# A two-layer mixture-of-experts kernel rebuilt with all experts resident in SBUF and token-major x

## The chip, the cores and the metric

The program runs on one core of one Trainium2 chip. The metric is the device time of one execution in microseconds (us). Several engines run in parallel from queues of their own and wait for one another on semaphores: TensorE (PE, with its weight loads as PEld), VectorE (DVE), ScalarE (ACT), GpSimd (POOL) and SyncE (SP), which here only issues DMA transfers.

## What is computed

x has 2 batches of 1024 tokens of 128 channels. Two layers follow one another; in each an attention and a mixture-of-experts feed-forward are added to x through a gate per channel, each behind a layer norm with a scale and a shift per channel (the modulation).

```python
def _L0_ffn_ref(x, Wr, br, W1, b1, W2, b2):
    ...
        topw, topi = jax.lax.top_k(probs, K)
    ...
        for e in range(E):
            h = jax.nn.gelu(xf @ W1[e] + b1[e], approximate=False)
            out = out + gates[:, e:e + 1] * (h @ W2[e] + b2[e])
...
            mw, mk, mv, mr, mg = mix
            xw = x + xx * (time_maa_w + mw)
            xk = x + xx * (time_maa_k + mk)
    ...
            r = xr @ Wr.T
            k = xk @ Wk.T
    ...
            def step(S, inp):
                r_t, k_t, v_t, d_t = inp
                kv = k_t[..., :, None] * v_t[..., None, :]
                y = jnp.einsum('bhk,bhkj->bhj', r_t, S + u[None, :, :, None] * kv)
                S = d_t[..., None] * S + kv
```

Attention 0 is a recurrence per channel (a running maximum, exponents, two running sums). FFN0 has 8 experts of 128 x 512 x 128, two of them for each token, with GELU and biases. Attention 1 mixes each token with the one before it (xx is their difference) by five learned mixes, projects them to r, k, v, g and a decay, and runs a recurrence of an 8 x 8 state per head; a norm per head, a gate and an output product follow. FFN1 is as FFN0, with SiLU and without biases.

## The kernel before

All five queues are written by hand. A generator for each piece of work yields its steps; on each engine a string in `ORDER` merges the streams: a is batch 0 from end to end, b is batch 1 up to attention 1's state loop, c and d are the two halves of batch 1 after it, f and s are the first and second products of the expert blocks, t the turning of their rows, h and w their hidden layer and copy on ACT, p and g POOL's scatter and gather, w, l and y on SP the weights, the rows in and the rows out.

**Expert work** is done in five groups: g0 and g1 are FFN0 of batch 0 and 1 (23 blocks each), g2 is FFN1 of batch 0 (23), g3 and g4 are FFN1 of batch 1's halves (15 each), 99 blocks of 128 row slots. DVE's routing (`route`) finds each token's two experts and slots. POOL scatters the normed tokens into the slots of `xg_rows` in HBM (L491, 128 rows each, "puts"). SP loads four blocks of rows at a time (L422) and, for each block, reads the block's expert number into a register (L406/L407) and loads that expert's 512 KB of weights from HBM into one of five buffers, `w_ring` (L408). PE turns the rows (L866), makes the first product (L886, 8 records to a block, since each 128-column product shows as two) and, after ACT's GELU (L640, four pieces with the block's bias `b1q`) or SiLU (L644), the second (L899). ACT copies the result to `ys` (L652), SP stores it in `y_rows` (L431), and when a whole group is stored POOL gathers each token's two rows (L506, "gets"). PE adds them up with the gates on a diagonal (L927), and DVE adds the sum to x (L1287).

**Layer norm** with x channel-major (channels on partitions): PE subtracts the mean by a product (L754), ACT squares and copies (L547, L549), PE sums the squares and spreads the root (L762, L770), DVE takes the root on 128 x 4 or 128 x 8 tiles (L1111 to L1118) and makes H (L1134, L1136).

**Attention 1's projections** (`attn1_proj`, L966 on PE): thirteen jobs over two 512-column blocks of each batch. A mix M of one of w, k, v, r, g is a product that DVE turns into the mixed input: L1314 forms (mix + constant) * xx, and L1317 adds h. A projection of it follows on PE. **The state loop** of batch 0 has 8 steps of 1024 columns, that of batch 1 has 8 steps for each of two halves: SP spreads V (through `v_rows`), POOL multiplies K and V (L520), DVE scans (L1350) and multiplies with r (L1359), PE sums the heads (L987).

## Time and profile before

| | |
|---|---|
| timed runs | 572.13, 577.52 and 575.51 us, median 575.51 |
| the profiled execution | span 644.2 us from its first to its last instruction; no other time of it is listed |
| mean granted PE clock in it | 0.842 of full speed |
| busy in it | PE 468.5 us, DVE 273.1, ACT 210.2, POOL 179.8 |
| HBM | 94.15 MB moved, mean 146 GB/s |

The profiled execution is 69 us longer than the median of the timed ones, so a place in the trace cannot be read as a place in a timed run without saying what is in that difference. Names such as PP (all of PSUM) and arena (a large shared buffer) stand for many pieces of work; the line tells which.

### The profile page before, as it was taken

The numbers are of one execution on the slowest core, as the hardware profiler recorded it, in microseconds if no ns is written. First come the engines' busy times: TensorE is split into PE (matmuls) and PEld (weight loads), VectorE is DVE, ScalarE is ACT, GpSimd is POOL, SyncE is SP. The second block draws the span as 40 slices with busy tenths as digits, with TensorE's granted clock in tenths as the row PEclk, the third lists the DMA queues.
The fourth block names the chain that finished last, engine by engine and source line by source line (L and its number), as shares of the span: only waits on it lengthen the run. The fifth ranks groups of instructions, "written<-read, shape, count | busy, mean of one in ns | idle before, by whom it ended". The sixth has DMA issues, their size and how long they took to land.

```text
span 644.2 us, 8035 instructions
## 1 busy us (share of the span) xinstructions
PE 468.5 (73%) x2601; PEld 358.5 (56%) x2601; DVE 273.1 (42%) x545; ACT 210.2 (33%) x491; POOL 179.8 (28%) x166
## 2 busy tenths in 40 slices
PE   6964625997355699989675888687898976479662
PEld 4631514997354585548243652245786866478662
DVE  1589883203000026369935468688664331001010
ACT  3276301574232244554110224212333332133320
POOL 2000065006307100143770007624204036401313
PEclk9976757799587799989895878689899898598985
DMA  8800042497484443657210006438766574397631
GB/s 300 314 1 0 0 185 68 127 312 222 134 237 132 143 130 111 175 136 215 55 50 8 0 2 232 143 102 233 212 205 181 182 208 147 96 280 227 185 112 45
DMA packets 54072, 94.15 MB, mean 146 GB/s; under 512 B 7336, under 2 KB 33552, under 8 KB 53648
## 3 DMA queue, kind: packets, MB, share of 16 engines
q1 hardware_dynamic: 49936, 85.26, 43.0%
q0 software_dynamic: 4096, 8.40, 4.1%
q8 instruction: 21, 0.34, 0.2%
q14 instruction: 19, 0.16, 0.1%
HBM read 74.36 MB, written 19.27 MB: 145 GB/s over the span
## 4 chain that ended last, share of the span: by engine, by line
PE 52%; DVE 21%; another core or an unknown queue 11%; DMA 6%; issue 4%; ACT 3%; SPq 1%; POOL 1%; POOLq 0%; DVEq 0%; ACTq 0%
PE PP L899 12%; PE PP L886 11%; PE PP L966 6%; DVE arena L1350 5%; PE PP L770 3%; PE PP L762 3%; DVE arena L1359 3%; PE PP L927 2%; PE PP L754 2%; DMA xg<-xg_rows 2%; PE PP L987 2%; DMA w_ring<-experts_dram 2%; PE PP L866 2%; PE PP L786 2%
## 5 line engine op out<-in xcount | busy, mean ns | idle before, releaser
L899 PE MATMUL PP<-w_ring,hid 128*128 128x128 f32 x792 | 113.8, 295 | 52.7 <-ACT hid L640 26.7
L899 PEld LDWEIGHTS PP<-w_ring,hid 128*128 128x128 f32 x792 | 104.0, 205 | 67.3 <-issue 64.6
L491 POOL DMA_INDIRECT xg_rows<-htok,row_of x64 | 70.4, 1100 | 205.3 <-DVE row_of L1250 187.3
L886 PE MATMUL PP<-xs,w_ring 128*128 128x128 f32 x792 | 108.9, 291 | 2.4 <-issue 1.6
L886 PEld LDWEIGHTS PP<-xs,w_ring 128*128 128x128 f32 x792 | 103.4, 207 | 10.3 <-issue 9.1
L506 POOL DMA_INDIRECT yt<-y_rows,row_of x64 | 65.7, 1027 | 122.8 <-DMA y_rows<-ys 103.9
L1287 DVE SCALAR_TENSOR_TENSOR x<-PP,gate,x 128x512 f32<-128x512 f32 x8 | 6.0, 750 | 174.9 <-PE PP L927 166.6
L520 POOL TENSOR_TENSOR arena<-arena 128x512 f32<-128x512 f32 (+1 forms) x24 | 39.9, 1676 | 126.6 <-DMA arena<-v_rows 123.0
L640 ACT ACTIVATE hid<-PP,b1q 128x128 f32<-128x128 f32 x184 | 51.2, 376 | 38.3 <-PE PP L886 20.5
L652 ACT ACTIVATE ys<-PP 128x128 f32<-128x128 f32 x99 | 28.0, 284 | 89.5 <-PE PP L899 71.6
L644 ACT ACTIVATE hid<-PP 128x512 f32<-128x512 f32 x53 | 31.7, 598 | 67.3 <-PE PP L886 43.9
L987 PE MATMUL PP<-arena,headsum 128*128 128x512 f32 x64 | 35.5, 661 | 14.5 <-DVE arena L1359 14.4
L1350 DVE TENSOR_TENSOR_SCAN arena<-arena 128x1024 f32<-128x1024 f32 (+1 forms) x16 | 34.7, 2171 | 2.0 <-POOL arena L520 1.4
L770 PE MATMUL PP<-ident,ln_rs 128*128 128x128 f32 x128 | 24.8, 374 | 11.2 <-DVE ln_rs L1118 11.2
L927 PE MATMUL PP<-dg,yt 128*128 128x128 f32 x128 | 21.0, 307 | 14.1 <-DMA yt<-y_rows,row_of 14.1
L770 PEld LDWEIGHTS PP<-ident,ln_rs 128*128 128x128 f32 x128 | 23.4, 281 | 12.9 <-DVE ln_rs L1118 12.4
L966 PE MATMUL PP<-arena,wproj 128*128 128x512 f32 x32 | 21.9, 800 | 9.5 <-DVE arena L1317 8.7
L927 PEld LDWEIGHTS PP<-dg,yt 128*128 128x128 f32 x128 | 17.4, 208 | 16.2 <-issue 14.2
L1359 DVE TENSOR_TENSOR arena<-arena 128x512 f32<-128x512 f32 (+1 forms) x24 | 24.3, 1011 | 3.9 <-PE PP L987 3.4
L987 PEld LDWEIGHTS PP<-arena,headsum 128*128 128x128 f32 x64 | 11.1, 202 | 26.5 <-DVE arena L1359 21.7
L547 ACT ACTIVATE arena<-PP 128x512 f32<-128x512 f32 x16 | 9.6, 598 | 49.2 <-PE PP L754 49.2
L1314 DVE SCALAR_TENSOR_TENSOR arena<-PP,cols,arena 128x512 f32<-128x512 f32 x20 | 14.9, 746 | 24.8 <-PE PP L966 21.4
(173 smaller groups left out, 590.6 us busy)
## 6 DMA issues: line engine op xcount, KB each, us to landing
w_ring<-experts_dram SPq DMA_DIRECT2D x99, 512.0 KB
y_rows<-ys SPq DMA_DIRECT2D x99, 64.0 KB
xg<-xg_rows SPq DMA_DIRECT2D x21, 256.0 KB
xg_rows<-arena SPq DMA_DIRECT2D x3, 1472.0 KB, 9.4
arena<-v_rows SPq DMA_DIRECT2D x8, 512.0 KB
arena<-v_rows SPq DMA_DIRECT2D x16, 256.0 KB
xg_rows<-arena SPq DMA_DIRECT2D x2, 960.0 KB, 14.5
x<-x_t_dram SPq DMA_DIRECT2D x4, 256.0 KB, 5.0
```

Source lines behind the costliest of these rows:

```text
L491: pool.indirect_dma_start(xg_rows[g], bass.IndirectOffsetOnAxis(row_of[:, g, k, t:t + 1], 0), htok[:, t, :], None, bounds_check=NQ[g] * P - 1,
L506: pool.indirect_dma_start(yt[:, k, t, :], None, y_rows[g], bass.IndirectOffsetOnAxis(row_of[:, g, k, t:t + 1], 0)).then_inc(s_got[t // TPB ...
L520: pool.tensor_tensor(vs[m % VS][:, 0:width], A["K"][:, at0:at0 + width], vs[m % VS][:, 0:width], ALU.mult).then_inc(s_kv[b], 1)
L640: act.activation(hid[:, n % HID, part], PP[:, n % 2, part], ACT.Gelu, bias=b1q[:, g % 2, q, c:c + 1]).then_inc(s_hid, 1)
L770: last = pe.matmul(ln_bank(l, b, i)[:, n * P:(n + 1) * P], ln_rs[:, b, 1, i, n:n + 1].broadcast_to([P, P]), ident[:], start=True, stop=True)
L886: last = pe.matmul(PP[:, n % 2, c * P:(c + 1) * P], w_ring[:, n % WR, c * P:(c + 1) * P], xs[:, m % 2, o:o + P], start=True, stop=True)
L899: last = pe.matmul(second_bank(n), hid[:, n % HID, c * P:(c + 1) * P], w_ring[:, n % WR, FH + c * P:FH + (c + 1) * P], start=(c == 0), sto ...
L927: last = pe.matmul(rest[:, n * P:(n + 1) * P], yt[:, r, t, :], dg[:, r, t, :], start=(F == 1 and r == 0), stop=(r == TOPK - 1))
L966: pe.matmul(job_bank(b, idx, i)[0:rows_], lhs, blk(src, i), start=True, stop=True).then_inc(s_mx[b], 1)
L987: last = pe.matmul(sums(b, i), headsum[:, j, :], blk(prod[n % 2], k), start=(j == 0), stop=(j == HK - 1), skip_group_check=True)
L1350: link(dve.tensor_tensor_scan(S[:, 1:width + 1], A["dec"][:, span], vs[m % VS][:, 0:width], start, ALU.mult, ALU.add))
L1359: link_prod(b, j, n, part, dve.tensor_tensor(prod[n % 2][:, 0:width], A["R"][:, span], S[:, 0:width], ALU.mult))
```

## The change

x is kept token-major (tokens on partitions). The layer norm takes its statistics on DVE (L1175, L1179), makes the normed tokens z there (L1191), and PE turns them back (L837), with scale and shift by ACT (L606). The eight experts of a layer lie in `wres` in SBUF, loaded once for each layer by eight DMAs of 512 KB. The first eight blocks of a group belong to experts 0 to 7 in turn and read `wres` in place; the others (15, 15, 15, 7 and 7 in the five groups, 59 of the 99) are "dynamic": DVE reads the block's expert into a register and copies that expert's 128 x 1028 numbers from `wres` into one of three `stage` buffers, once the block three before it has left it (`staged`). A row of payload is now 130 wide: z, the token's destination row, and its gate. ACT scales a block's result by the gate as it copies it, and POOL scatters it to its destination in `y_rows` (L566, "sends", one for each block); SP loads those rows with plain DMAs, two for each 512 tokens (L477), and DVE adds them up. POOL's gets, the diagonal gates and PE's sums over them are gone, and so is POOL's share of the state loop: the K times V product is DVE's (L1444). In attention 1's projections DVE no longer adds h: PE makes a second product of the same weights with h into the same PSUM bank (L1009), ahead of that with the mixed part (L1010). The bonus term is added in PSUM too. Each batch has two PSUM banks of its own, and an expert block has one of three. The order strings are all new.

```diff
-    xg_rows = [nc.dram_tensor(f"xg_rows{g}", (NQ[g] * P, P), F32, kind="Internal").ap() for g in range(NG)]
-    y_rows = [nc.dram_tensor(f"y_rows{g}", (NQ[g] * P, P), F32, kind="Internal").ap() for g in range(NG)]
+    xg_rows = [nc.dram_tensor(f"xg_rows{g}", (NQ[g] * P, ROW), F32, kind="Internal").ap() for g in range(NG)]
+    y_rows = [[nc.dram_tensor(f"y_rows{F}{b}", (TOPK * T, P), F32, kind="Internal").ap() for b in range(NB)] for F in range(2)]
...
-        x = sb("x", [P, N])
...
-        w_ring = sb("w_ring", [P, WR, 2 * FH])
-        xg = sb("xg", [P, XG, UNIT, P])
+        wres = sb("wres", [P, NE, WE])
+        stage = sb("stage", [P, WS, WE])
+        xg = sb("xg", [P, XG, UNIT, ROW])
...
+        def dynamic_block(d):
+
+            g = max(k for k in range(NG) if D0[k] <= d)
+            return Q0[g] + NE + d - D0[g]
...
+        def weights_of(g, q):
+
+            if q < NE:
+                return wres[:, q, :]
+            return stage[:, (D0[g] + q - NE) % WS, :]
...
             def weights():
-                for g in range(NG):
-                    for q in range(NQ[g]):
-                        n = Q0[g] + q
-                        yield
-                        if q == 0:
-                            sp.wait_ge(s_expert, g + 1)
-                        if n >= WR:
-                            sp.wait_ge(s_p2, n - WR + 1)
-                        e = sp.value_load(expert[0:1, g, q:q + 1], min_val=0, max_val=2 * NE - 1)
-                        sp.dma_start(w_ring[:, n % WR, :], wp_d[bass.ds(e, 1)].rearrange("o p n -> p (o n)")).then_inc(s_w[n % WR], 16)
+
+                for e in range(NE):
+                    yield
+                    if e == 0:
+                        sp.wait_ge(s_stage, D0[NB])
+                        sp.wait_ge(s_p2, Q0[NB - 1] + NE)
+                    sp.dma_start(wres[:, e, 0:2 * FH], wp_d[NE + e]).then_inc(s_res[e], 16)
...
                 for g in range(NG):
-                    for q in range(NQ[g]):
-                        n = Q0[g] + q
-                        yield
-                        sp.wait_ge(s_ys, n + 1)
-                        sp.dma_start(y_rows[g][q * P:(q + 1) * P, :], ys[:, n % YR, :]).then_inc(s_yst[n % YR], 16)
...
+                    F, b, blocks_ = GROUPS[g]
+                    for i in blocks_:
+                        for k, name in enumerate(("K", "R")):
+                            yield
...
+                            row0 = k * T + i * BLK
+                            sp.dma_start(tiles(blk(A1[b][name], i)),
+                                         y_rows[F][b][row0:row0 + BLK, :].rearrange("(t p) d -> p t d", p=P)).then_inc(s_y[b][i], 16)
...
+
+            def sends():
 
                 for g in range(NG):
-                    for t in range(GT[g]):
...
-                            pool.indirect_dma_start(yt[:, k, t, :], None, y_rows[g],
-                                                    bass.IndirectOffsetOnAxis(row_of[:, g, k, t:t + 1], 0)).then_inc(s_got[t // TPB], 16)
...
-                            yield
-                            pool.wait_ge(*read_count(b, job("k"), part[-1]))
-                            pool.wait_ge(s_vs[m % VS], 16 * (m // VS + 1))
-                            pool.tensor_tensor(vs[m % VS][:, 0:width], A["K"][:, at0:at0 + width], vs[m % VS][:, 0:width],
-                                               ALU.mult).then_inc(s_kv[b], 1)
...
+                    F, b, _ = GROUPS[g]
+                    for q in range(NQ[g]):
+                        n = Q0[g] + q
+                        m = U0[g] + q // UNIT
+                        yield
+                        pool.wait_ge(s_ys, n + 1)
+                        pool.indirect_dma_start(y_rows[F][b], bass.IndirectOffsetOnAxis(xg[:, m % XG, q % UNIT, C_IDX:C_IDX + 1].bitcast(I32), 0),
+                                                ys[:, n % YR, :], None, bounds_check=TOPK * T - 1, oob_is_err=False).then_inc(s_sc[n % YR], 16)
...
-                    act.activation(ys[:, n % YR, :], second_bank(n), ACT.Copy).then_inc(s_ys, 1)
...
+                        act.wait_ge(s_p2, n + 1)
+                        if n >= YR:
+                            act.wait_ge(s_sc[n % YR], 16 * (n // YR))
+                        act.activation(ys[:, n % YR, :], expert_bank(n)[:, 0:P], ACT.Copy,
+                                       scale=xg[:, m % XG, q % UNIT, C_GATE:C_GATE + 1]).then_inc(s_ys, 1)
...
+                        if q < NE:
+                            pe.wait_ge(s_res[q], 16 * (GROUPS[g][0] + 1))
+                        else:
+                            pe.wait_ge(s_stage, D0[g] + q - NE + 1)
...
                         else:
-                            f = MORDER.index(name)
-                            pe.wait_ge(s_xf[b], BPB * f + i + 1)
+                            f, mixed = MORDER.index(name), True
+                            pe.wait_ge(s_mxd[b], BPB * f + i + 1)
                             lhs, src = wproj[:, {"k": 0, "v": 1, "r": 2, "g": 3}[name], :], xf[f % 2]
-                        pe.matmul(job_bank(b, idx, i)[0:rows_], lhs, blk(src, i), start=True, stop=True).then_inc(s_mx[b], 1)
+
+                        if mixed:
+                            pe.matmul(own_bank(b, i)[0:rows_], lhs, h_blk(b, i), start=True, stop=False)
+                        pe.matmul(own_bank(b, i)[0:rows_], lhs, blk(src, i), start=not mixed, stop=True).then_inc(s_mx[b], 1)
...
+                    for n in range(TPB):
...
+                        ins = dve.bn_stats(stats[:, b, i, n, :], x[:, b, TPB * i + n, :])
...
+                    for n in range(TPB):
+                        ins = dve.bn_aggr(mean_var[:, b, i, n, :], stats[:, b, i, n, :])
...
+                    for n in range(TPB):
+                        ins = dve.tensor_scalar(htok[:, b, TPB * i + n, 0:P], x[:, b, TPB * i + n, :], mean_var[:, b, i, n, 0:1],
+                                                ln_rs[:, b, 1, i, n:n + 1], ALU.subtract, ALU.mult)
...
+            def staged():
+                for g in range(NG):
+                    for q in range(ND[g]):
+                        d = D0[g] + q
+                        yield
+                        if q == 0:
+                            dve.wait_ge(*lane(s_expert, g))
...
+                        if d >= WS:
+                            dve.wait_ge(s_p2, dynamic_block(d - WS) + 1)
+                        e = dve.value_load(expert[0:1, g, q:q + 1], min_val=0, max_val=NE - 1)
+                        dve.tensor_copy(stage[:, d % WS, :], wres[:, bass.ds(e, 1), :].rearrange("p o n -> p (o n)")).then_inc(s_stage, 1)
...
-                        dve.scalar_tensor_tensor(at, job_bank(b, idx, i), col(C_MAA + 1 + MIXES.index(name)), blk(xx, i), ALU.add,
+                        dve.scalar_tensor_tensor(at, own_bank(b, i), col(C_MAA + 1 + MIXES.index(name)), blk(xx, i), ALU.add,
                                                  ALU.mult).then_inc(s_mxd[b], 1)
-                        dve.wait_ge(*read_count(b, idx, i))
-                        dve.tensor_tensor(at, at, h_blk(b, i), ALU.add).then_inc(s_xf[b], 1)
...
+                    link(dve.tensor_tensor(v[:, 1:width + 1], A["K"][:, span], v[:, 1:width + 1], ALU.mult))
...
-                    link(dve.tensor_tensor_scan(S[:, 1:width + 1], A["dec"][:, span], vs[m % VS][:, 0:width], start, ALU.mult, ALU.add))
+                    link(dve.tensor_tensor_scan(v[:, 1:width + 1], A["dec"][:, span], v[:, 1:width + 1], start, ALU.mult, ALU.add))
```

On SP, in FFN0's group g0, the rows before stand for the loading of weights and the storing of results; ISA rows belong to the register.

```order
L407 TENSOR_LOAD expert [waits second_products]
L407 ISA x2
L408 ISA
L408 DMA w_ring<-experts_dram 128x1024
L431 DMA y_rows<-ys 128x128 [waits rows_copied] x2
L422 DMA xg<-xg_rows 128x3x128 [waits rows_turned]
L407 TENSOR_LOAD expert [waits second_products]
L407 ISA x2
```

In the program after, SP has none of these in FFN0, and the register read stands on DVE, ahead of a copy into `stage`; here on DVE in the same group, around the addition of attention 0's result to x (gate_rows is the gate by rows).

```order
L1346 TENSOR_LOAD expert [waits second_products]
L1346 ISA x2
L1347 ISA
L1347 COPY stage<-wres 128x1028
L1346 TENSOR_LOAD expert [waits second_products]
L1346 ISA x2
L1347 ISA
L1347 COPY stage<-wres 128x1028
L1363 TENSOR_TENSOR arena<-PP,gate_rows 128x512 [waits bank_filled01,gate_rows_copied,bank_filled00,bank_filled10]
L1364 TENSOR_TENSOR x<-x,arena 128x512 [waits dve_chain]
L1363 TENSOR_TENSOR arena<-PP,gate_rows 128x512 [waits bank_filled01,bank_filled00,gate_rows_copied,bank_filled11,dve_chain]
L1364 TENSOR_TENSOR x<-x,arena 128x512 [waits dve_chain]
```

SP's transfers of weights have become register reads and copies in DVE's queue, each of which waits for a second product three dynamic blocks back and holds up what stands behind it.

On PE, batch 0's projections in attention 1 before (arena is the mixed input, w_ring marks expert blocks of g1 in between):

```order
L966 MATMUL PP<-arena,wproj 128x512 [waits attn1_mix_ready0,attn1_dve_read0] x2
L966 MATMUL PP<-arena,maaw 128x512 [waits attn1_act_read0] x2
L966 MATMUL PP<-arena,tdw 64x512 [waits attn1_mix_ready0,attn1_dve_read0]
L886 MATMUL PP<-xs,w_ring 128x128 [waits hidden,rows_turned_copied,expert_loaded0]
L886 MATMUL PP<-xs,w_ring 128x128 x3
L966 MATMUL PP<-arena,tdw 64x512 [waits attn1_mix_ready0,attn1_dve_read0]
L966 MATMUL PP<-arena,wproj 128x512 [waits attn1_mix_ready0,attn1_act_read0]
L899 MATMUL PP<-w_ring,hid 128x128 [waits hidden,rows_copied]
L899 MATMUL PP<-w_ring,hid 128x128 [waits hidden] x3
L966 MATMUL PP<-arena,wproj 128x512 [waits attn1_mix_ready0,attn1_act_read0]
```

And after, with H as the second product's input:

```order
L1010 MATMUL PP<-arena,maaw 128x512 [waits attn1_act_read0,attn1_dve_read0] x2
L1009 MATMUL PP<-H,wproj 128x512 [waits attn1_dve_read0]
L1010 MATMUL PP<-arena,wproj 128x512
L1009 MATMUL PP<-H,wproj 128x512 [waits attn1_dve_read0]
L1010 MATMUL PP<-arena,wproj 128x512
L1010 MATMUL PP<-arena,maaw 128x512 [waits attn1_act_read0] x2
L1009 MATMUL PP<-H,tdw 64x512 [waits attn1_dve_read0]
L1010 MATMUL PP<-arena,tdw 64x512
L1009 MATMUL PP<-H,tdw 64x512 [waits attn1_dve_read0]
L1010 MATMUL PP<-arena,tdw 64x512
```

The expert blocks have left this stretch (all but three second products of g1 stand ahead of its first product), and each projection is now two products, of which the first waits for DVE's reading of the mix and no longer for the mix with h added.

On POOL, behind the scatter of batch 1's tokens into their slots in FFN0, before (gets of g0, then the state loop's products):

```order
L491 DMA xg_rows<-htok,row_of 2944x128 x7
L506 DMA yt<-y_rows,row_of 128x128 [waits rows_stored3,rows_stored4,rows_stored2,rows_stored5,rows_stored1,rows_stored0]
L506 DMA yt<-y_rows,row_of 128x128 x15
L520 TENSOR_TENSOR arena<-arena 128x1024 [waits attn1_v_spread0,attn1_act_read0]
```

And after, where sends (rows from ys to y_rows) alternate with the puts of g1:

```order
L553 DMA xg_rows<-arena,row_of 2944x130 x2
L566 DMA y_rows<-ys,xg 2048x128 [waits rows_copied]
L553 DMA xg_rows<-arena,row_of 2944x130
L566 DMA y_rows<-ys,xg 2048x128 [waits rows_copied]
L553 DMA xg_rows<-arena,row_of 2944x130 [waits bank_read11]
L553 DMA xg_rows<-arena,row_of 2944x130
L566 DMA y_rows<-ys,xg 2048x128 [waits rows_copied] x2
L553 DMA xg_rows<-arena,row_of 2944x130
```

A block's result now goes out by POOL behind the block, and no longer waits in HBM for the whole group.

## Rows read from the trace of the kernel before

**Rows 1.** Stretch, its us, PE, PEld, DVE, ACT, POOL busy, clock, DMA share, GB/s.

```profile
0.00:118.00 118.00, 72.39 (x274) 49.79 (x274) 75.73 (x172) 42.02 (x52) 24.02 (x30) 0.78 0.33 122
118.00:236.00 118.00, 82.52 (x606) 77.28 (x605) 8.28 (x26) 50.62 (x174) 31.50 (x32) 0.83 0.63 190
236.00:326.00 90.00, 78.42 (x365) 47.43 (x365) 63.77 (x64) 37.63 (x99) 28.79 (x14) 0.96 0.46 129
326.00:427.00 101.00, 76.01 (x258) 43.58 (x258) 58.52 (x126) 21.18 (x36) 32.66 (x31) 0.76 0.22 71
427.00:645.00 218.00, 159.17 (x1103) 140.38 (x1101) 66.77 (x160) 58.80 (x131) 62.80 (x60) 0.87 0.59 177
```

**Rows 2.** The chain of waits by line: 118 to 236, 326 to 427, 427 to 645 us.

```profile
by line: another core or an unknown queue 24.6%; PE PP L899 21.6%; PE PP L886 19.0%; DMA w_ring<-experts_dram 8.8%; DMA xg<-xg_rows 4.2%; PE PP L927 3.8%; PE PP L866 3.7%; ACT hid L640 3.3%; PE PP L925 2.7%; issue 2.3%; PE PP L850 1.6%; SPq
...
by line: PE PP L966 18.0%; another core or an unknown queue 10.9%; issue 7.8%; DVE arena L1317 6.7%; PE PP L770 5.4%; PE PP L987 4.7%; PE PP L1014 3.7%; DVE arena L1314 3.6%; PE PP L754 3.6%; PE PP L819 3.5%; PE PP L762 3.4%; PE PP L1021 2.
...
by line: PE PP L899 20.8%; PE PP L886 20.0%; another core or an unknown queue 12.7%; issue 4.0%; PE PP L927 3.4%; DMA xg<-xg_rows 3.2%; PE PP L987 3.1%; DMA arena<-v_rows 3.0%; POOL yt L506 2.6%; DVE arena L1350 2.6%; ACT hid L644 2.2%; DVE
```

**Rows 3.** POOL, ACT and SP at 543 to 547 us, timeline: start, us, instruction.

```profile
543.70 0.97 POOL L491 DMA_INDIRECT xg_rows<-htok,row_of  x1 [0.30 <-issue]
544.63 0.28 ACT L652 ACTIVATE ys<-PP 128x128 f32<-128x128 f32 x1 [3.98 <-remote]
...
546.02 0.32 SPq L408 DMA_DIRECT2D w_ring<-experts_dram  x1
```

**Rows 4.** GELU, a group of the page: busy, mean ns, idle before.

```profile
L640 ACT ACTIVATE hid<-PP,b1q 128x128 f32<-128x128 f32 x184 | 51.2, 376 | 38.3 <-PE PP L886 20.5
```

**Rows 5.** Three windows among expert blocks, columns as in Rows 1.

```profile
123.00:144.00 21.00, 20.23 (x176) 19.85 (x176) 0.00 (x0) 15.18 (x56) 0.00 (x0) 1.00 0.87 282
160.00:180.00 20.00, 8.49 (x50) 8.53 (x51) 0.00 (x0) 5.96 (x21) 6.80 (x7) 0.66 0.47 142
480.00:500.00 20.00, 15.86 (x105) 12.36 (x103) 10.53 (x35) 6.96 (x15) 8.02 (x8) 0.96 0.63 195
```

**Rows 6.** Expert products in the chain from 427 us: start, us, what.

```profile
558.79 2.05 PE PP L899 x8
560.84 3.00 PE PP L886 x16
```

**Rows 7.** DVE, groups by form: busy us, mean ns, idle before.

```profile
L1317 DVE TENSOR_TENSOR arena<-arena,H 128x512 f32<-128x512 f32 x20 | 20.7, 1037 | 0.7
...
L1136 DVE TENSOR_SCALAR H<-arena,mod 128x512 f32<-128x512 f32 x16 | 7.8, 489 | 0.6
...
L1114 DVE TENSOR_TENSOR ln_rs<-ln_rs 128x8 f32<-128x8 f32 x21 | 3.5, 166 | 0.7
```

**Rows 8.** POOL, groups by form, columns as in Rows 7.

```profile
L491 POOL DMA_INDIRECT xg_rows<-htok,row_of x64 | 70.4, 1100 | 205.3 <-DVE row_of L1250 187.3 <-issue 18.0
...
L520 POOL TENSOR_TENSOR arena<-arena 128x1024 f32<-128x1024 f32 x8 | 20.1, 2517 | 83.2 <-DMA arena<-v_rows 80.0 <-DMA y_rows<-ys 3.1
```

**Rows 9.** POOL and DVE in the state loop, 319 to 323 us, timeline.

```profile
320.13 1.95 POOL L506 DMA_INDIRECT yt<-y_rows,row_of  x1 [0.30 <-issue]
...
319.03 2.29 DVE L1350 TENSOR_TENSOR_SCAN arena<-arena 128x1024 f32<-128x1024 f32 x1
321.36 1.23 DVE L1359 TENSOR_TENSOR arena<-arena 128x1024 f32<-128x1024 f32 x1
```

**Rows 10.** First and last of batch 0's sixteen puts in FFN0, timeline.

```profile
83.97 2.08 POOL L491 DMA_INDIRECT xg_rows<-htok,row_of  x1 [79.60 <-DVE row_of L1250]
...
107.80 0.97 POOL L491 DMA_INDIRECT xg_rows<-htok,row_of  x1 [0.30 <-issue]
```

**Rows 11.** Batch 1's projections in the chain from 326 us, the longest piece.

```profile
389.67 12.06 PE PP L966 x22
```

**Rows 12.** The copy of the last block, timeline.

```profile
622.68 0.28 ACT L652 ACTIVATE ys<-PP 128x128 f32<-128x128 f32 x1 [0.79 <-PE PP L899]
```

998 lines of the change are left out of this document (519 added, 479 removed), and 28 rows, old and new, of the table ORDER.

## The prediction

> **What bounds the kernel now.** I first read the busy time by stretch [rows 1]. Up to 118 us lies attention 0, from 118 mostly expert blocks of FFN0, from 236 batch 0's projections and state loop, from 326 the way to FFN1, and from 427 FFN1 with batch 1's state loop. PE is the busiest engine everywhere but in the first stretch, and its clock is full only where expert blocks run without gaps (1.00 from 123 to 144 us [rows 5]); DVE works 8.3 of 118 us in the second stretch.
>
> Then the chain of waits by line [rows 2]. Its piece "another core or an unknown queue" is 24.6% of 118 us (29.0), 10.9% of 101 (11.0) and 12.7% of 218 (27.7), in all 67.7 us. At such a place POOL runs an indirect DMA, and the signal of a second product reaches ACT 3.98 us late [rows 3]. The span less these pieces is 644.2 - 67.7 = 576.5 us, and the median of the timed runs is 575.51. So I take the late signals as belonging to the profiled execution, and sum in a frame without them, where before is 576.5: 118, 89, 90, 90 and 190 us for the five stretches. A timed run is then that sum, with nothing added.
>
> What is left in the chain: in FFN0 the products (L899 and L886, 40.6%), the weights' DMA 8.8%, the rows' DMA 4.2%, gate sums and biases (L927, L925) 6.5%; in FFN1 the same in smaller shares.
>
> **Up to the first expert block.** Two layer norms lie on this way. In the third stretch such a norm has L770, L754 and L762 in the chain with 5.4 + 3.6 + 3.4 = 12.4% of 101, or 12.5 us [rows 2], partly at a low clock. The new one has 8 statistics, 8 aggregations, 8 normings of a 128-wide tile and 8 turnings: 24 small DVE operations at 0.17 to 0.25 us (0.166 for a 128x8 one [rows 7]), some 5 us, and turnings of 2. I take 5 us saved in each norm, 10 in all. The 16 puts take 24 us before [rows 10] and stay. First block at 118 - 10 = 108 us. Bounds: 0 and -16.
>
> **FFN0.** At full clock 176 PE records fill a window of 21 us [rows 5]; with 16 for a block's products and one for its turning that is 10.4 blocks, 2.03 us each. ACT needs four GELUs of 0.376 [rows 4] and a copy of 0.28 [rows 3], 1.8 us, and stays beside it. A static block is then 2.05 us, with no weights to wait for. A dynamic block needs a register read and a copy on DVE. The read: a signal that let ACT start at 544.63 let SP issue its transfer at 546.02, 1.39 us later [rows 3], most of it reading the expert's number into a register. The copy of 128 x 1028: a 128x512 operation takes 489 ns [rows 7], a 128x8 one 166, so twice 0.323 and 0.17 make 0.82; a 1024-wide one with two inputs takes 1.23 [rows 9]. Together 2.2 to 2.6; were the read as short as a small operation it would be 1.0, and with another third of a microsecond for the wait on the ring 3.0. The copies can run three blocks ahead but stand in DVE's queue with the routing of batch 1, so I take 2.4 us for a dynamic block, near 2.25 plus a little. Sum: 16 x 2.05 + 30 x 2.4 + 3 for the first rows = 108, to 216 us. All 46 blocks run before attention 1 here; before, g1's were spread over batch 0's projections, and much of the second and third stretch was shared.
>
> POOL in this time has 46 sends and 16 puts. At 1.10 and 0.30 for issue [rows 3, 8] that is 87 us of 108, beside the blocks. **One rule speaks against it.** The rows show an indirect DMA that overlaps DVE's two-input product taking 1.95 us, where the mean of such puts is 1.10 [rows 8, 9]. The Trainium skill, page "SBUF — State Buffer", section "SBUF: two separate sides", says that an fp32 `tensor_copy` from SBUF to SBUF locks GpSimd out of the port that it shares with VectorE, so that it cannot write the descriptors of its DMAs; it gives some 620 ns alone and 3100 ns beside such a copy. This case's trace has no such copy, and agrees in direction with 1.95; by 3.1 us for each of 62 transfers FFN0 would last 192 us. The sum here goes by the rows; the mechanism is a rival below.
>
> **Projections of batch 0.** They now stand alone: 26 products and 10 of h's share. Eleven products took 12.06 us [rows 11], 1.1 each, in a stretch with clock 0.76; at 0.96, as from 236 to 326 us [rows 1], 0.87. 36 products are 31 to 40 us; I take 34, to 250. What DVE loses is 10 additions of 1.04 us [rows 7] for each batch, which stood between a mix and its projection; with two blocks in turn PE's products cover them, so h's share alone is worth +9 us on PE at worst, and at best -10 where PE waited for them.
>
> **State loop of batch 0.** POOL's K times V (2.52 us [rows 8]) ran under DVE. On DVE it costs 1.23 as any product of 1024; with the scan, 2.29, and the product with r, 1.23 [rows 9], a step is 4.75 and with issue 5.0, eight are 40. Batch 1's ten mixes and their preparation (13 us of DVE) stand between them, and some gaps: 60 us, to 310. Before, this point was at 326 - 29 = 297: 13 us are lost here. Bounds 50 and 68.
>
> **To the first block of FFN1**, 90 us before. Batch 1's projections leave this way (L966, L1317 and L1314, 28.3% of 101, 28.6 us) and the norm's products (12.5); the new norm is 6, and the puts and batch 0's routing, so far beside that work, stand bare with some 14. So 90 - 41 + 20 = 69, to 379. Bounds 60 and 84.
>
> **FFN1.** PE is busy 159 us in the fifth stretch [rows 1] of the 190. The gate sums leave (L927, 3.4% of 218, 7 us) and the norms' products of batch 1's halves, some 8 (an estimate, two thirds of the 12.5 us above). That leaves 144, if the 29 dynamic blocks find cover in batch 1's state loop, whose DVE steps stand in the same queue. Behind the last block lie 21.5 us now [rows 12]; without eight gets in a row about 13 remain. 144 + 13 = 157, to 536. Bounds 145 and 180.
>
> 108 + 108 + 34 + 60 + 69 + 157 = **536 us**, 7% under 575.5.
>
> **The rivals.** (1) *DVE's staging is the pace of the experts*: 3.0 us for each dynamic block, 59 x 0.6 = 35 us more, 571 at most, about 560 where FFN1 covers a third. For it: a register read is slow on SP; against: three buffers.
> (2) *POOL is the pace*, by the port rule or by contention: 1.95 + 0.30 = 2.25 us a transfer [rows 9], 62 make 140 us in FFN0 (+32), and FFN1's 69 make 155 (a few us more): 570. Six `ys` buffers and then PE wait for it.
> (3) *PE's clock falls* (slower). From 160 to 180 us PE was busy 8.5 of 20 us and the granted clock was 0.66, a mixture of its levels of 1.2 and 2.4 GHz; a half-clock block is 2.05 + 1.50 = 3.55 us [rows 5, 6]. If the gaps ahead of dynamic blocks bring that state, they cost 59 x 1.15 = 68 us, 604. It decides from 46 us lost, 3.2 us for each dynamic block. Against: with PE busy 15.9 of 20 us the clock was 0.96 [rows 5], and 2.05 of 2.4 us is more than that.
> (4) *Everything is hidden*: dynamic blocks at 2.05 (59 x 0.35 = 21 us less) and the lower bounds of the first and fourth terms (6 + 10): 499, or 490 with a shorter tail.
> (5) *The late signals are real*: then 163 indirect transfers instead of 128, most beside expert blocks, give back the gain; 576.5 = 575.5 speaks against it, and I count it with the third.
>
> **How the numbers follow.** Forecast (506 to 560) 0.54, (1) 0.12, (2) 0.13, (3) with (5) 0.11, (4) 0.10. The range reaches from (4) to between (2) and (3): 488 to 590, which leaves out some 0.15. A difference of 1%, 5.8 us, is about what can be told from no change here. Faster by more: 0.54 + 0.12 + 0.10 and 0.05 of (2), 0.81; within 1%: 0.07 of (2) and (3); slower 0.12.
>
> **What would show it.** In the changed kernel's profile: the first expert product near 108 us; expert blocks of FFN0 without waits for weights, each dynamic one about 2.4 us apart and PE waiting on the copy (L1347) if (1) holds, or on ACT's copy behind POOL's sends if (2) does; DVE's L1317 gone and PE's second products (L1009) 0.87 us each; state steps of 5 us; 13 us behind the last block. The prediction is wrong if the register read costs much more on DVE than on SP, if sends come behind the blocks, or if the clock in FFN0 is below 0.9.

## The result, and the profile after

| | before | after |
|---|---|---|
| median | 575.48 us (572.13 to 577.52, four runs) | 518.43 us (517.1 to 522.16, four runs) |
| ratio, with its 95% interval | | 0.903 (0.898 to 0.909) |
| profiled execution | span 644.2 us | 517.1 us, span 515.3 |
| mean granted PE clock | 0.842 | 0.855 |
| HBM | 94.15 MB | 48.62 MB |

A ratio counts the runs that lie within 1.5% of the fastest of their kernel; in `h_on_dve`, below, these are three of six, and its profile is of one of the other three.

The change takes 57 us off; the forecast was 39 off, at 536. The page of the kernel after, first part, the chain by engine, and one group:

```profile
PE 404.1 (78%) x2313; PEld 306.1 (59%) x2313; DVE 313.5 (61%) x783; ACT 215.2 (42%) x481; POOL 176.7 (34%) x188
...
PE 53%; DVE 16%; issue 11%; DMA 8%; POOL 8%; ACT 3%; POOLq 0%; SPq 0%; DVEq 0%; ACTq 0%
...
L1347 DVE COPY stage<-wres 128x1028 f32 x59 | 42.0, 714 | 79.4 <-PE PP L943 51.8
```

The busy line answers to 468.5 us of PE and 273.1 of DVE before (461.6 and 269.9 in the second profile of before, below): PE has some 60 us less to do and DVE some 42 more; the 59 copies into `stage` alone take 42.0. The chain holds no piece "another core or an unknown queue".

The profile of before had 67.7 us of late signals, so it can't be laid beside this one place by place. The unchanged kernel before was therefore profiled once more (the run `before_again`, below). Its time was 577.66 us and its span 575.9, and its chain has no such piece. Windows of it, columns as in [rows 1]:

```profile
0.00:118.00 118.00, 75.52 (x277) 50.75 (x278) 76.48 (x175) 42.86 (x54) 24.01 (x30) 0.69 0.34 122
118.00:207.00 89.00, 80.33 (x621) 74.73 (x619) 10.08 (x24) 51.18 (x177) 31.45 (x32) 0.93 0.79 255
207.00:297.00 90.00, 78.20 (x356) 46.60 (x355) 61.67 (x65) 36.19 (x97) 31.29 (x17) 0.96 0.46 128
297.00:387.00 90.00, 72.24 (x245) 40.76 (x244) 51.34 (x118) 20.27 (x35) 28.96 (x28) 0.75 0.23 73
387.00:577.00 190.00, 155.32 (x1109) 135.54 (x1108) 70.31 (x165) 59.61 (x132) 64.38 (x60) 0.91 0.66 205
```

And of the kernel after: six stretches cut at the milestones that the prediction named, and behind them three pieces of FFN0 and one that a later experiment is compared with:

```profile
0.00:104.00 104.00, 51.65 (x188) 36.58 (x188) 84.16 (x254) 42.34 (x50) 20.43 (x37) 0.72 0.78 157
104.00:215.00 111.00, 100.93 (x803) 96.46 (x803) 41.67 (x98) 75.63 (x248) 62.90 (x61) 0.91 0.23 72
215.00:250.00 35.00, 33.42 (x69) 11.39 (x68) 16.43 (x43) 11.49 (x18) 1.95 (x2) 0.95 0.58 180
250.00:309.00 59.00, 54.32 (x122) 20.41 (x121) 52.99 (x63) 15.40 (x24) 0.00 (x0) 0.97 0.20 58
309.00:381.00 72.00, 45.22 (x147) 27.77 (x148) 61.27 (x178) 7.93 (x14) 18.14 (x17) 0.63 0.25 67
381.00:516.00 135.00, 118.53 (x990) 113.50 (x988) 56.98 (x152) 62.41 (x129) 73.27 (x71) 0.96 0.24 72
136.00:160.00 24.00, 19.79 (x170) 19.01 (x168) 8.53 (x12) 14.98 (x52) 18.63 (x18) 0.95 0.13 45
160.00:182.00 22.00, 17.59 (x127) 17.23 (x128) 8.19 (x31) 11.71 (x38) 10.03 (x11) 0.74 0.40 114
182.00:215.00 33.00, 32.66 (x280) 31.13 (x277) 13.57 (x27) 26.73 (x87) 16.45 (x16) 1.00 0.26 88
256.00:315.00 59.00, 55.93 (x127) 21.30 (x127) 53.04 (x59) 15.15 (x24) 0.00 (x0) 0.97 0.21 62
```

From the timelines of these two executions, the milestones in us:

| end of stage | before again | after | length before | length after | difference |
|---|---|---|---|---|---|
| first expert product | 117.2 | 104.2 | 117.2 | 104.2 | -13.1 |
| batch 0's state loop | 292.6 | 308.9 | 175.4 | 204.7 | +29.3 |
| first product of FFN1 | 390.4 | 380.8 | 97.8 | 71.9 | -25.9 |
| last result copied | 554.5 | 501.4 | 164.1 | 120.5 | -43.5 |
| end | 575.9 | 515.3 | 21.4 | 13.9 | -7.5 |

The kernel after is behind until 309 us and wins everything afterwards. In the last stretch, FFN1 with the tail, PE is busy 118.53 of 135 us, where it had 155.32 of 190: some 37 us of work and 18 of waiting are gone. FFN1 alone, without the tail, has PE busy 148.16 of 164.1 us before and 116.81 of 120.6 after: of its 43.5 us some 31 are work and 12 waiting.

Where the work went is read from PE's groups by line in the last stretch. Before (from 388 us):

```profile
L899 PE MATMUL PP<-w_ring,hid 128*128 128x128 f32 x424 | 57.2, 284 | 4.3 <-ACT hid L644 4.2
L886 PE MATMUL PP<-xs,w_ring 128*128 128x128 f32 x424 | 57.1, 287 | 1.8 <-issue 1.5 <-DMA w_ring<-experts_dram 0.3
L987 PE MATMUL PP<-arena,headsum 128*128 128x512 f32 x31 | 16.9, 630 | 2.0 <-DVE arena L1359 2.0
L927 PE MATMUL PP<-dg,yt 128*128 128x128 f32 x64 | 9.6, 314 | 14.0 <-DMA yt<-y_rows,row_of 14.0
```

After:

```profile
L943 PE MATMUL PP<-stage,hid 128*128 128x128 f32 x232 | 30.5, 279 | 0.1
L931 PE MATMUL PP<-xs,stage 128*128 128x128 f32 x232 | 29.7, 276 | 1.6 <-ACT ys L724 1.6
L931 PE MATMUL PP<-xs,wres 128*128 128x128 f32 x192 | 25.0, 284 | 0.0
L943 PE MATMUL PP<-wres,hid 128*128 128x128 f32 x192 | 24.6, 278 | 0.0
...
L1032 PE MATMUL PP<-arena,headsum 128*128 128x512 f32 x12 | 6.1, 594 | 0.0
```

The expert products themselves are 114.3 us before and 109.8 after, 4.5 less. The sums over heads (L987, now L1032) fell from 16.9 to 6.1 us because 11 of batch 1's 16 scans now run before 381 us (from 310.09 on), where before all but three stood in FFN1. The last scan of the run before_again and then of the kernel after, DVE's timeline of each:

```profile
450.54 1.29 DVE L1350 TENSOR_TENSOR_SCAN arena<-arena,carry 128x512 f32<-128x512 f32 x1
```

```profile
413.63 1.28 DVE L1447 TENSOR_TENSOR_SCAN arena<-arena,carry 128x512 f32<-128x512 f32 x1
```

There is room for them in the stretch 309 to 381, since batch 1's projections (L966 until 381.0 before) now stand in batch 0's state loop and end at 304.3. The other PE work of batch 1's attention (norm per head, gate, output product; L1014, L1000, L1021, L1006) went with it: 8.5 us before, 3.2 after (L1052, L1061, L1044). The gate sums (L927, 9.6 us) became additions on DVE with 2.9 us of turnings (L971), and the layer norm's products (L754, L762, L770) fell from 6.3 us to 1.2 (L837).

In FFN0 the pace of dynamic blocks is seen at DVE, PE and POOL, and g1's start in the chain. DVE, then PE and POOL of the kernel after, timeline:

```profile
138.69 0.70 DVE L1347 COPY stage<-wres 128x1028 f32 x1 [2.20 <-PE PP L943]
140.48 0.70 DVE L1347 COPY stage<-wres 128x1028 f32 x1 [1.10 <-PE PP L943]
...
138.66 1.06 PE L943 MATMUL PP<-stage,hid 128*128 128x128 f32 x8
...
140.54 1.49 POOL L566 DMA_INDIRECT y_rows<-ys,xg  x1 [0.30 <-ACT ys L724]
...
145.51 0.98 POOL L566 DMA_INDIRECT y_rows<-ys,xg  x1 [0.30 <-issue]
```

Copies follow one another at 1.79 us. The 1.10 us of idle time in front of one are not the register read alone: the record of the product that releases the copy at 140.48 ends at 139.72, 0.76 us ahead (as at the copies beside it), and the read lies in these 0.76. With 0.70 for the copy that is 1.46 us, while a block's 16 products on PE take 0.89 + 0.89 = 1.78. So the copies wait for PE, and DVE doesn't slow PE: its products from `stage` wait 0.0 us for them in FFN0 (L931, a row under `copy_twice`).

The chain of the kernel after, at the start of g1 and at the end (start, us, what):

```profile
155.40 0.98 POOL xg_rows L553
...
157.96 2.40 DMA xg_rows<-arena,row_of
...
160.38 3.02 DMA xg<-xg_rows
...
163.54 1.10 PE PP L907 x4
...
502.78 2.91 DMA y_rows<-ys,xg
...
506.23 3.47 DMA arena<-y_rows
```

The last put of batch 1 goes out at 155.40 between g0's sends, its data land at 160.36, the rows come in until 163.40, and only then PE turns them. From 136 to 182 us PE is busy 37.4 of 46 us and the granted clock dips to 0.74; from 182 to 215, inside g1, PE is busy 32.66 of 33 at 1.00.

### The profile page after: what moved, and what is told of

The parts are those of the page before. It is cut to its first block, busy times and chain, and to the rows that moved or that the text cites. A ratio compares the mean times of both kernels' runs of the same rounds, so it can differ in the third digit from the quotient of the medians.

```text
span 515.3 us, 7317 instructions
## 1 busy us (share of the span) xinstructions
PE 404.1 (78%) x2313; PEld 306.1 (59%) x2313; DVE 313.5 (61%) x783; ACT 215.2 (42%) x481; POOL 176.7 (34%) x188
## 2 busy tenths in 40 slices
DMA packets 50486, 48.62 MB, mean 94 GB/s; under 512 B 6678, under 2 KB 41156, under 8 KB 50448
## 4 chain that ended last, share of the span: by engine, by line
PE 53%; DVE 16%; issue 11%; DMA 8%; POOL 8%; ACT 3%; POOLq 0%; SPq 0%; DVEq 0%; ACTq 0%
PE PP L931 14%; PE PP L943 12%; PE PP L1010 9%; POOL xg_rows L553 7%; PE PP L1032 4%; PE PP L1009 4%; DMA xg<-xg_rows 3%; PE PP L907 3%; DMA y_rows<-ys,xg 2%; DMA xg_rows<-arena,row_of 2%; PE PP L879 2%; PE PP L837 2%; DVE htok L1191 1%; POOL y_rows L566 1%; DVE stats L1175 1%
## 5 line engine op out<-in xcount | busy, mean ns | idle before, releaser
L566 POOL DMA_INDIRECT y_rows<-ys,xg x99 | 103.7, 1047 | 99.1 <-ACT ys L724 79.0
L1347 DVE COPY stage<-wres 128x1028 f32 x59 | 42.0, 714 | 79.4 <-PE PP L943 51.8
L943 PE MATMUL PP<-stage,hid 128*128 128x128 f32 x472 | 62.4, 278 | 2.0 <-ACT hid L708 1.9
L931 PE MATMUL PP<-xs,stage 128*128 128x128 f32 x472 | 61.3, 276 | 1.6 <-ACT ys L724 1.6
L943 PEld LDWEIGHTS PP<-stage,hid 128*128 128x128 f32 x472 | 57.2, 192 | 4.8 <-ACT hid L708 3.5
L931 PEld LDWEIGHTS PP<-xs,stage 128*128 128x128 f32 x472 | 56.7, 192 | 2.7 <-issue 1.4
L931 PE MATMUL PP<-xs,wres 128*128 128x128 f32 x320 | 46.3, 302 | 1.0 <-ACT xs L690 1.0
L931 PEld LDWEIGHTS PP<-xs,wres 128*128 128x128 f32 x320 | 44.1, 218 | 2.3 <-issue 2.3
L1032 PE MATMUL PP<-arena,headsum 128*128 128x512 f32 x64 | 39.3, 720 | 5.5 <-DVE arena L1452 5.5
L943 PE MATMUL PP<-wres,hid 128*128 128x128 f32 x320 | 41.6, 277 | 0.0
L943 PEld LDWEIGHTS PP<-wres,hid 128*128 128x128 f32 x320 | 38.3, 192 | 0.4 <-ACT hid L708 0.2
L837 PE MATMUL PP<-ident,htok 128*128 128x128 f32 x64 | 14.0, 365 | 25.4 <-DVE htok L1191 25.4
L606 ACT ACTIVATE H<-PP,mod,one_c 128x512 f32<-128x512 f32 x16 | 12.4, 776 | 38.1 <-PE PP L837 38.0
```

What stands on the lines that cost most here:

```text
L566: pool.indirect_dma_start(y_rows[F][b], bass.IndirectOffsetOnAxis(xg[:, m % XG, q % UNIT, C_IDX:C_IDX + 1].bitcast(I32), 0), ys[:, n % YR, ...
L931: last = pe.matmul(expert_bank(n)[:, c * P:(c + 1) * P], w[:, c * P:(c + 1) * P], xs[:, m % 2, o:o + P], start=True, stop=True)
L943: last = pe.matmul(expert_bank(n)[:, 0:P], hid[:, n % HID, c * P:(c + 1) * P], w[:, FH + c * P:FH + (c + 1) * P], start=(c == 0), stop=(c ...
L1032: last = pe.matmul(own_bank(b, i), headsum[:, j, :], blk(vs[m % VS], k), start=False, stop=(j == HK - 1), skip_group_check=True)
L1347: dve.tensor_copy(stage[:, d % WS, :], wres[:, bass.ds(e, 1), :].rearrange("p o n -> p (o n)")).then_inc(s_stage, 1)
```

## The experiments

All ratios are to the kernel before, whose median beside these runs was 574.9 to 576.6 us; 0.01 of ratio is 5.8 us.

**The kernel after, again (`after_again`), unchanged.** 

> The changed kernel once more, as the measure for the others on the same chip: 518 us, a ratio of 0.903 to the kernel before, within 0.5%.

Measured: 517.73 us (516.6 to 519.54), ratio 0.902 (0.896 to 0.907). The other kernels are read against this.

**The kernel before, again (`before_again`), unchanged, a single run.** 

> The kernel before, unchanged, for a second profile. Theory: the pieces in which signals of PE came 3 to 9 us late while POOL ran indirect transfers (67.7 us of the chain) belong to that one profiled execution; here the span is 570 to 580 us and the chain has next to no such pieces. Rival: they belong to profiling this kernel and are there again, with a span of about 640.

Measured: 577.66 us, rows above. The late signals belonged to one execution. Leaving them out of the sum was right, and the fifth rival falls.

**h added on DVE (`h_on_dve`).** PE's second products are left away.

```diff
-                            f, mixed = MORDER.index(name), True
-                            pe.wait_ge(s_mxd[b], BPB * f + i + 1)
+                            f = MORDER.index(name)
+                            pe.wait_ge(s_xf[b], BPB * f + i + 1)
...
+                        dve.wait_ge(*read_count(b, idx, i))
+                        dve.tensor_tensor(at, at, h_blk(b, i), ALU.add).then_inc(s_xf[b], 1)
```

> The changed kernel with the last part undone: DVE adds h to the mix (20 additions of 128x512) and PE makes one product for each projection. Theory: in the projections PE is busy without gaps, so the 20 second products (0.9 to 1.0 us each) lie on the path and the additions would be half hidden behind the other block: 5 to 12 us faster than the changed kernel, 506 to 513. Rival: the addition lies between a mix and its projection and is not hidden, 20 x 0.7 to 1.0 us against 20 x 0.9: no difference, 515 to 521. Second rival: the additions also delay the state loop on DVE: 8 us slower, 526.

Measured: runs from 517.8 to 529.16 us, median 525.69; ratio 0.906 (0.899 to 0.914), an interval that overlaps that of the kernel after. The profile is of a run at 528.49. Taking 22 us of products (L1009: 17.7 + 4.2) off PE brought nothing, so the theory that PE's products are the limit in the projections fell. The mean granted clock was lower in all its runs (0.817 to 0.838, for 0.851 to 0.862 in `after_again`), in the profiled one from 222 us on (0.72, 0.57 and 0.83 in three stretches up to 315, against 1.00, 0.89 and 0.97 in `after_again`), which raised the next question: does h's share help because it keeps PE at its higher level?

**h added on DVE, PE's products kept as filler (`h_dve_filler`).** The edit above, but the product with H stays and is overwritten by the one behind it:

```diff
                         if mixed:
-                            pe.matmul(own_bank(b, i)[0:rows_], lhs, h_blk(b, i), start=True, stop=False)
-                        pe.matmul(own_bank(b, i)[0:rows_], lhs, blk(src, i), start=not mixed, stop=True).then_inc(s_mx[b], 1)
+                            pe.wait_ge(s_mxd[b], BPB * f + i + 1)
+                            pe.matmul(own_bank(b, i)[0:rows_], lhs, h_blk(b, i), start=True, stop=True)
+                            pe.wait_ge(s_xf[b], BPB * f + i + 1)
+                        pe.matmul(own_bank(b, i)[0:rows_], lhs, blk(src, i), start=True, stop=True).then_inc(s_mx[b], 1)
```

> The kernel with h added on DVE, but with PE's 20 second products kept as filler (each is overwritten by the product behind it). The run without them was 522 to 529 us, with TensorE's granted clock at 0.57 to 0.82 from 222 to 315 us, where the changed kernel had 0.89 to 1.00. Theory: the clock made most of that difference, since PE had fewer products to make and gaps ahead of them; with the filler the clock is back above 0.9 and the time within 3 us of the changed kernel, 516 to 521. Rival: the additions on DVE are late themselves; then the filler comes on top of them, 527 to 535.

Measured: 527.7 us (521.57 to 528.47), ratio 0.918 (0.911 to 0.925), about 9 us above the kernel after. Its window from 256 us, and then the chain from 200 to 320 us by line, of this run and of the kernel after:

```profile
256.00:315.00 59.00, 53.64 (x118) 19.49 (x117) 56.56 (x71) 14.64 (x22) 0.00 (x0) 0.94 0.19 54
```

```profile
by line: PE PP L1010 25.7%; DVE arena L1449 11.5%; PE PP L1008 9.4%; DVE arena L1410 8.6%; issue 8.5%; DVE arena L1446 6.0%; PE PP L943 5.6%; PE PP L931 5.2%; DVE arena L1454 4.1%; PE PP L1032 3.3%; DVE arena L1421 2.3%; DVE arena L1413 2.0
```

```profile
by line: PE PP L1010 38.4%; PE PP L1009 15.5%; PE PP L1032 13.2%; PE PP L943 5.4%; PE PP L931 4.6%; issue 2.6%; PE PP L1030 2.4%; ACT L579 2.1%; DVE arena L1410 1.9%; PE PP L1044 1.5%; DVE htok L1191 1.4%; DVE arena L1452 1.0%; DVE arena L1
```

With the same number of products on PE and the clock at 0.94 (0.97 in the row of the kernel after for the same stretch; 0.91 and 0.79 in the two stretches ahead, for 1.00 and 0.89 in `after_again`) the time is still 9 us longer. So the clock is not most of it, and that theory fell. DVE is busy 56.56 of 59 us, and scans and K times V stand in the chain (L1449 11.5%, L1446 6.0%), where the kernel after has almost only PE's products. Of the twenty additions of 0.69 us ten stand in batch 0's projections and ten, from 270.98 us on, in DVE's queue just where batch 0's state loop fills it, as the rival said. The loss lies there and on the way to FFN1: FFN0 ends 1 us later than in the kernel after, FFN1's first product starts at 391.9 us instead of 380.8, and FFN1 is as long. An addition also stands between a mix and its projection; this run doesn't part that wait from DVE's load.

**h's share alone, on the kernel before (`before_h_psum`).**

```diff
-                        pe.matmul(job_bank(b, idx, i)[0:rows_], lhs, blk(src, i), start=True, stop=True).then_inc(s_mx[b], 1)
+                        if mixed:
+                            pe.matmul(job_bank(b, idx, i)[0:rows_], lhs, h_blk(b, i), start=True, stop=False)
+                        pe.matmul(job_bank(b, idx, i)[0:rows_], lhs, blk(src, i), start=not mixed, stop=True).then_inc(s_mx[b], 1)
...
-                        dve.wait_ge(*read_count(b, idx, i))
-                        dve.tensor_tensor(at, at, h_blk(b, i), ALU.add).then_inc(s_xf[b], 1)
```

> The kernel before with the last part of the change alone: h's share as a second product in PSUM, L1317's 20 additions gone. Theory: PE has expert blocks and batch 1's projections in the same stretches, so 20 products more (0.9 to 1.0 us) weigh as much as 20 additions of 0.7 to 1.0 that lie between a mix and its projection: 568 to 580, no difference to 576. Rival: the additions were on the path and the products fill gaps, with a better clock: 8 to 15 us faster, 560 to 568.

Measured: 576.54 us (574.25 to 580.36), ratio 1.004 (1.001 to 1.008): no gain. Windows of it:

```profile
207.00:297.00 90.00, 80.51 (x355) 46.65 (x354) 51.86 (x50) 35.75 (x95) 28.17 (x14) 0.98 0.46 126
297.00:387.00 90.00, 75.36 (x271) 43.41 (x270) 44.70 (x110) 20.46 (x35) 30.93 (x30) 0.87 0.24 76
```

Against the kernel before, DVE is relieved by 9.8 and 6.6 us, and the clock of the second stretch is 0.87 for 0.75; neither shortens the whole. Here DVE had slack (61.67 of 90), and the twenty additions cost nothing. Read with `h_dve_filler`, h's share seems worth something only beside a full DVE.

**K times V of batch 0 back on POOL (`kv_on_pool`).**

```diff
+                    pool.tensor_tensor(v[:, 1:T + 1], A["K"], v[:, 1:T + 1], ALU.mult).then_inc(s_kv, 1)
...
-                    link(dve.tensor_tensor(v[:, 1:width + 1], A["K"][:, span], v[:, 1:width + 1], ALU.mult))
+                    if b:
+                        link(dve.tensor_tensor(v[:, 1:width + 1], A["K"][:, span], v[:, 1:width + 1], ALU.mult))
```

> The changed kernel with the K times V product of batch 0's state loop back on POOL (8 products of 128x1024). Theory: PE is busy 54 of 59 us in this stretch, so that taking 8 x 1.22 us off DVE wins little, and scans beside POOL's products are slower (3.98 us against 2.29 in the trace of the kernel before): 516 to 526. Rival: DVE's steps set the stretch, and 6 to 10 us are won: 508 to 512.

Measured: 523.43 us (521.26 to 526.41), ratio 0.906 (0.901 to 0.910), some 2 us above by the ratio, whose interval overlaps that of the kernel after, and 6 by the medians. DVE's forms of 1024 columns:

```profile
L1464 DVE TENSOR_TENSOR arena<-arena 128x1024 f32<-128x1024 f32 x8 | 13.4, 1672 | 0.2
```

Eight products left DVE, but its products with r now take 1.67 us, where they take 1.22 with POOL idle (L1452 of the kernel after); its scans take 2.34 for 2.29. Moving this product to DVE was right by a little at most.

**No staging (`no_stage`).** Dynamic blocks take the weights of expert q mod 8 from `wres` in place; no register read, no copy. The second layer's weights are loaded into `wres` once all blocks of FFN0 are done.

```diff
-            if q < NE:
-                return wres[:, q, :]
-            return stage[:, (D0[g] + q - NE) % WS, :]
+            return wres[:, q % NE, :]
```

> The changed kernel with the staging left out: DVE reads no expert number and copies nothing, and a dynamic block uses the weights of expert q mod 8 in place (so the choice of the expert is left out). Theory: the 59 copies (0.71 us each, with a register read of some 1.1) are hidden behind three buffers, since dynamic blocks follow one another as fast as static ones in the trace (1.79 us): 516 to 520, no difference. Rival: they hold up other work in DVE's queue in FFN1 and cost some 0.2 us for each block: 505 to 510. The predicted price of 2.4 us for a dynamic block against 2.05 would give 59 x 0.35 = 21 us, 497.

Measured: 511.58 us (510.1 to 512.05), ratio 0.889 (0.883 to 0.896): staging costs 6 to 7 us in all, between what the theory and the rival gave, for 42 us of copies on DVE. FFN0's last second product ends at 210.8 us there, in the kernel after at 215.1, and FFN1 is 2 us shorter.

**The copy made twice (`copy_twice`).**

```diff
+                        link(dve.tensor_copy(stage[:, d % WS, :], wres[:, bass.ds(e, 1), :].rearrange("p o n -> p (o n)")))
                         dve.tensor_copy(stage[:, d % WS, :], wres[:, bass.ds(e, 1), :].rearrange("p o n -> p (o n)")).then_inc(s_stage, 1)
```

> The changed kernel with each staged copy made twice (59 copies of 0.71 us more on DVE). Theory: a register read of 1.08 and a copy of 0.71 are 1.79, just PE's pace, so a second copy makes DVE the pace of the dynamic blocks: 2.55 us against 1.79 for some 44 of them that three buffers do not cover, 25 to 35 us slower, 543 to 553. Rival: DVE has slack, within 5 us of 518.

Measured: 524.89 us (522.58 to 527.94), ratio 0.916 (0.907 to 0.924): 59 x 0.70 = 41 us more of DVE cost 7 to 8. The blocks did slow down, as DVE's timeline shows, and then PE's first products from `stage` in FFN0 (104 to 216 us), of this run and of the kernel after:

```profile
138.15 0.70 DVE L1347 COPY stage<-wres 128x1028 f32 x1 [0.76 <-DVE x L1365]
...
142.46 0.70 DVE L1347 COPY stage<-wres 128x1028 f32 x1 [1.09 <-PE PP L943]
```

```profile
L931 PE MATMUL PP<-xs,stage 128*128 128x128 f32 x240 | 32.9, 281 | 4.2 <-DVE stage L1348 4.1
```

```profile
L931 PE MATMUL PP<-xs,stage 128*128 128x128 f32 x240 | 31.7, 276 | 0.0
```

Two blocks take 4.3 us, 2.15 each instead of 1.79: a step of 0.76 + 1.43 us on DVE is longer than PE's 1.78, and PE waits 4.1 us for copies in FFN0. The theory that staging sets the pace fell, and its step of 1.08 + 0.71 had taken idle time for the read: most of the 41 us is absorbed by waits that were there anyway.

**Puts first (`puts_first`).** g1's puts stand ahead of g0's sends, with ten result buffers.

```diff
-WS, XG, HID, YR, VS = 3, 4, 2, 6, 4
+WS, XG, HID, YR, VS = 3, 4, 2, 10, 4
...
-        "p16 s2 p2 s p s2 p s p s p s p s2 p2 s2 p2 s p s p2 s2 p s p s29 p16 s7 p s2 p s p2 s2 p s p2 s2 p s12 p8 s26 ",
+        "p16 s p9 s p s p s p s p s p s p s p s38 p16 s7 p8 s19 p8 s26 ",
```

> The changed kernel with ten buffers of results in place of six (four lie in weights of attention 0 that are no longer used) and POOL's order changed: the puts of g1 come nearly all ahead of the sends of g0, and those of g3 ahead of g2's last sends. Theory: POOL's queue (16 puts and some 18 sends at 1.28 us each) sets when g1 starts in FFN0; the last put moves from 156 to some 143 us, and g1 then waits for the sends that free its slots, so it starts 6 to 9 us earlier: 508 to 513. Rival: g1 waits for the landing of g0's sends or PE for the results' buffers, and nothing is won: 517 to 521.

Measured: 535.93 us (533.39 to 536.94), ratio 0.932 (0.927 to 0.938), 18 us slower instead of faster. The chain in FFN0, its window from 104 us, and PE's longest wait in FFN1:

```profile
134.78 2.18 DMA y_rows<-ys,xg
...
137.04 3.32 DMA xg<-xg_rows
```

```profile
104.00:136.00 32.00, 24.23 (x184) 23.40 (x184) 7.89 (x28) 18.91 (x59) 15.27 (x16) 0.82 0.17 51
```

```profile
427.39 0.87 PE L911 MATMUL PP<-ident,xg 128*128 128x128 f32 x3 [9.44 <-DMA xg<-xg_rows]
```

The last put came 9 us earlier (146.47), but a unit of `xg` is free only when all sends of its four blocks have landed, and these now stood behind puts: rows for g0 itself came late (PE 24.23 of 32 us from 104 to 136 at clock 0.82, for 30.88 at 0.91 in the kernel after). From its first block to its last product FFN0 is only 1.5 us longer for it, since g1 then runs with fewer gaps. Most of the loss is in FFN1, where the puts of g3 had been put ahead of g2's sends: PE stands 9.44 us for rows at 427.39, behind a send that lands at 424.60, and FFN1 takes 131.6 us instead of 120.5. The theory had freed one buffer and not the next.

**Deep rings (`deep_rings`).** Seven units of rows and thirteen results, in parts of `arena` that are free then, and all puts first.

```diff
-WS, XG, HID, YR, VS = 3, 4, 2, 6, 4
+WS, XG, HID, YR, VS = 3, 7, 2, 13, 4
...
+        "p32 s46 p16 s7 p8 s19 p8 s26 ",
```

> The changed kernel with deeper rings: seven units of rows and thirteen results instead of four and six (the extra ones lie in parts of the arena that are free during the experts), and POOL's order with all puts of a group ahead of the sends that wait. The run with ten results and four units was 18 us slower, because units of rows are held until their sends have landed. Theory: in FFN0 POOL's queue (16 puts and the sends between them) keeps g1 from starting; with the rings deep enough its last put comes at 135 us instead of 156 and its first product at 148 instead of 164: 10 to 14 us faster than the changed kernel, 504 to 508. Rival: sends put off are as late at the other end, or the rows arrive late anyway, and nothing is won: 515 to 521.

Measured: 519.84 us (518.11 to 521.11), ratio 0.907 (0.901 to 0.912), no gain. Its chain in FFN0, and then its window from 160 us:

```profile
171.91 5.34 DMA arena<-y_rows
...
187.40 1.11 PE PP L854 x4
```

```profile
160.00:182.00 22.00, 20.29 (x180) 20.10 (x180) 4.88 (x11) 17.17 (x57) 17.06 (x17) 1.00 0.36 102
```

g1 now runs without its gap (clock 1.00 from 160 to 182), but PE then waits for batch 0's third norm: its rows (`y_rows`) come back until 177.25, pass DVE's sums and the norm, and reach PE at 187.40. The last second products of FFN0 end at 216.9 us, in the kernel after at 215.1, and attention 1's first projection starts at 213.1 instead of 211.2; its first block had come 2.1 us later, so that FFN0 is as long as in the kernel after.

**Deep rings, and the norm moved behind g1's blocks (`deep_moved`).** The order strings of PE, ACT and DVE put batch 0's third norm after g1's last blocks; POOL has the old order in FFN1.

```diff
-        "w h w h w t a w h2 w h a2 w2 a16 b20 a11 c2 t2 h2 w2 h t h w2 c2 h w h2 c w2 t h2 w h w2 h t h w c h w2 h2 w2 "
+        "w h w h w t w h2 a w h a3 w2 a16 b20 a11 c2 t2 h2 w2 h t h w2 c2 h w h2 c w2 t h2 w h w2 h t h w c h w2 h2 w2 "
```

> As the run with deeper rings, with POOL's old order in FFN1 and, on PE, ACT and DVE, the third layer norm of batch 0 moved behind more of g1's expert blocks. In the run with deeper rings g1 started some 15 us earlier, but PE then stood at that norm's turning until batch 0's results had been sent, loaded and added (187 us), as before. Theory: with the norm further back in the three queues the blocks of g1 run through, and FFN0 ends 8 to 14 us earlier: 504 to 511. Rival: the norm only comes later too, and attention 1 waits for it: 516 to 522.

Measured: 522.99 us (520.81 to 523.37), ratio 0.906 (0.901 to 0.910). Windows:

```profile
160.00:184.00 24.00, 24.00 (x217) 24.00 (x217) 2.70 (x5) 20.07 (x69) 18.81 (x18) 1.00 0.33 95
184.00:215.00 31.00, 22.69 (x162) 19.65 (x161) 18.71 (x54) 16.56 (x53) 11.14 (x11) 0.90 0.39 143
```

PE is full to 184 us and then busy 22.69 of 31, where the kernel after has 32.66 of 33 from 182 on. All but two second products are done by 206.3 us (211.4 in the kernel after), but attention 1 waits for the norm: its first projection starts at 210.2, for 211.2 in the kernel after, and its four records take 3.75 us instead of 2.06. Starting g1 early wins nothing a second time.

**The kernel before without its stream of weights (`before_no_weights`).** Only the first five blocks' weights are loaded; all others use what is in the ring.

```diff
-                        if n >= WR:
-                            sp.wait_ge(s_p2, n - WR + 1)
-                        e = sp.value_load(expert[0:1, g, q:q + 1], min_val=0, max_val=2 * NE - 1)
-                        sp.dma_start(w_ring[:, n % WR, :], wp_d[bass.ds(e, 1)].rearrange("o p n -> p (o n)")).then_inc(s_w[n % WR], 16)
+                        if n < WR:
+                            sp.dma_start(w_ring[:, n, :], wp_d[n]).then_inc(s_w[n], 16)
```

> The kernel before, with the transfers of weights left out but for the first five (each block uses what lies in its buffer, so the choice of the expert is left out; SP reads no expert numbers either). Theory: weights from HBM are a small part of what is gained; the chain of the kernel before has 4.7% of 118 us and 3.5% of 190 us of them, 12 us: 560 to 567. Rival: the resident experts are most of the gain of 57 us, since the transfers also slow the puts, gets and rows: 530 to 545.

Measured: 566.1 us (563.57 to 570.41), ratio 0.981 (0.973 to 0.988). A kernel before that has no weights to wait for, and no expert numbers to read on SP, gains 9 us by the medians and 11 by the ratio, of the 57. Its FFN0 has PE 83.24 of 89 us at clock 0.98, against 80.33 at 0.93.

No kernel that does the whole work was faster than the kernel after.

## Why the prediction was right, and what in it was not

The direction and where the gain lies held: FFN0 and batch 0's state loop get no shorter, and the gain comes before the first block, on the way to FFN1, in FFN1 and in the tail. By the prediction's own steps:

- **First block 108 us:** 104.2, against 117.2 in `before_again`. The first put goes out 9.7 us earlier (75.26 us for 84.96), which is near the 10 priced for the two norms, and the sixteen puts, which were to stay at 24 us, take 22.5 for 24.8. No run isolates the norms in this.
- **FFN0 to 216 us:** 215. The sum is right by two errors that cancel. A static block was priced at 2.05 us and a dynamic one at 2.4; at full clock either takes PE 1.78 for its products and 0.11 for its turning (four turnings in 0.43 us, from 181.74), 1.9, so 46 blocks are 87 us and not 105. Read and copy were mis-sized: 2.2 to 2.6 us were expected, and 0.76 + 0.70 were measured, under three buffers. What filled the rest the sum hadn't. PE is idle 10 of the 111 us, most of them where g1's puts stand between g0's sends and its rows behind them (163.54). Some 5 us are lost by products at the lower clock (24 records from 166.41 take 5.1 us, and 2.7 at clock 1.00; those from 104.16 on are as slow), and 7 are PE's other work in this stretch. That 216 was met is luck.
- **Projections to 250, state loop to 310:** 250 and 308.9. h's share was bounded by +9 and -10 us; undoing it in the kernel after (`h_on_dve`) cost 3 us by the ratio and 8 by the median, on the good side of zero but not clear of noise by the ratio; on the kernel before it is worth nothing.
- **To FFN1's first block, 379:** 380.8. The puts stand bare there, as the sum said, and are dearer than the 14 us that it gave them and the routing together: the chain from 349.83 to 371.25 us, 21 us, is batch 0's puts in FFN1.
- **Tail 13:** 13.9. It ends in the last send, the load of its rows and DVE's sum (rows above), with no gets in a row.
- **FFN1 144:** 120.5. This is the step that was mis-sized, by 23 us, and more than the whole error of 18. It took from PE's busy time only the gate sums and the norms' products (15 us), and let batch 1's state loop stay in FFN1 as cover. In fact 11 of its 16 scans stand ahead of FFN1 (three before), and 16 us of PE work went with them (10.8 in the sums over heads, 5.3 behind them); the expert products took 4.5 us less, and the 159 us themselves, from the profile with the late signals, are 155 in `before_again`. That PE would hardly wait in FFN1 was right (3.8 us). The moved work could have been read from PE's queue, which runs in the program's order: of the 32 records of batch 1's sums over heads, 20 stand there ahead of FFN1's first expert product.

**The rivals.** (1) Staging as the pace: not so, by `no_stage` (6 to 7 us for all of it) and `copy_twice` (7 to 8 more for double). (2) POOL as the pace: half seen. Puts and sends in one queue do delay g1, but when the delay was gone (`deep_rings`) the time stayed, as batch 0's third norm became the end. At the port, a send or put that overlaps a staging copy does take longer: 61 of them average 1.14 us and the longest takes 1.50, the 100 others average 1.01. At 140.54 POOL starts 0.06 us into a copy and takes 1.49; one that starts at 145.51, while DVE waits, takes 0.98. Nearly all that start in a copy's first 0.4 us end 1.54 to 1.57 us after its start, so they stand until the copy is done. The Trainium skill, page "SBUF — State Buffer", section "SBUF: two separate sides", says that such a copy locks GpSimd out of the port that both share; the trace agrees, but no transfer beside one of these copies of 0.70 us takes the page's 3100 ns. The transfer of 1.95 us from which the prediction argued [rows 9] was a get, not a put, and ran beside a scan for 1.19 us before DVE's product began; and the trace of before does have copies from SBUF to SBUF, sixteen of one column each (L1344, L1352). (3) The clock: it does fall, to 0.74 at g1's gap and to 0.63 on the way to FFN1, but not in the dynamic blocks where these run without a gap (1.00 from 182 to 215 us). (4) Everything hidden: right for the pace of blocks, wrong for FFN0's end. (5) fell with `before_again`.

**Where the 57 us come from.** Shown by a run: some 10 from weights that no longer stream, of which staging gives 6 or 7 back. Measured, but not clear of noise by the ratio: 3 to 8 from h's share, with DVE as full as it is here, and some 2 to 6 from K times V on DVE. The rest, the greater part of the 57, was not isolated and is only read from the traces: work of batch 1 (projections, then eight more of its sixteen scans) moved into DVE's and PE's room ahead of FFN1, the norms' and gate sums' products that left PE, and the shorter tail. These parts can't be added, since each was measured with the others in place.

**Open.** What ends FFN0 at 215 us. Two ends meet there, g1's blocks and the way of batch 0's last results through HBM and the third norm; with one shortened the other held. A kernel that shortens both wasn't tried.

## What to carry to other kernels

When an order is rebuilt, go through the last stretch's work by line and ask of each group whether it is still there: the largest error here was work of the other batch that had moved out and was counted as if it had stayed. A step that relieves an engine is worth what that engine's queue is short of at that place (h's share: nothing at 62 of 90 us busy, perhaps 3 to 8 us at 53 of 59). A wait that the profile names can have a second one right behind it, so ask what is late next before rebuilding buffers for it.

## What the runs showed of the hardware

On DVE a copy whose address comes from a register starts 0.76 us after the record of the product that it waits for has ended, the register read included, where on SP 1.39 us lay between a signal and such a transfer [rows 3]. The copy of 128 x 1028 fp32 numbers takes 0.70 us, where a two-input product of 1024 takes 1.22. An indirect DMA that POOL starts just inside such a copy takes up to 1.5 us, where 0.98 is its time without one: it stands until the copy is done. While POOL multiplies, DVE's fp32 products are longer: 1.67 us for 1.22 in `kv_on_pool`. The late second-product signals beside indirect DMAs, 67.7 us in the first profile of before, came back in the chain of none of the thirteen later profiles.
